# An LSTM scan of 1024 steps: input products from three bfloat16 parts, shorter sums for f and g, h0 in two float16 parts

**Trace summary.** The page is one execution under the profiler, slowest core; times in us unless marked ns, Lnnn a source line. Parts: engine busy times, 40 slices in busy tenths (PEclk is TensorE's granted clock), DMA queues, the critical chain, the costliest instruction groups (busy, mean ns, idle before and its releaser), DMA issues.

```text
span 1863.7 us, 123078 instructions
## 1 busy us (share of the span) xinstructions
PE 1848.1 (99%) x53210; PEld 1842.8 (99%) x53210; DVE 1329.0 (71%) x9825; ACT 920.8 (49%) x6645; POOL 5.8 (0%) x8
## 2 busy tenths in 40 slices
PE   8999999999999999999999999999999999999998
PEld 8999999999999999999999999999999999999997
DVE  5777777777777777777777777777777777777776
ACT  3445444555555554455454555444554445544543
POOL 1000000000000000000000000000000000000000
DMA  2000000000000000000000000000000000000000
GB/s 93 4 5 4 4 4 5 4 4 5 4 4 4 4 4 5 4 4 4 4 26 5 4 4 4 4 4 4 5 4 15 5 4 4 4 4 4 5 14 6
DMA packets 2241, 14.17 MB, mean 8 GB/s; under 512 B 416, under 2 KB 672, under 8 KB 1568
## 3 DMA queue, kind: packets, MB, share of 16 engines
q1 hardware_dynamic: 1696, 6.30, 0.9%
HBM read 4.20 MB, written 2.10 MB: 3 GB/s over the span
## 4 chain that ended last, share of the span: by engine, by line
PE 98%; DVE 1%; issue 0%; DMA 0%; ACT 0%; POOLq 0%; SPq 0%; POOL 0%; DVEq 0%
PE xw_ps L241 25%; PE o_ps L229 12%; PE i_ps L229 12%; PE f_ps L216 7%; PE f_ps L222 6%; PE g_ps L222 6%; PE g_ps L216 6%; PE o_ps L235 6%; PE i_ps L235 6%; PE o_ps L209 4%; PE i_ps L209 3%; PE f_ps L204 2%; PE g_ps L204 2%; PE g_ps L205 1%; PE f_ps L205 1%
## 5 line engine op out<-in xcount | busy, mean ns | idle before, releaser
L241 PE MATMUL xw_ps<-x_sb,wx_sb 128*128 128x32 f32 (+1 forms) x2016 | 616.5, 401 | 6.9 <-DVE wx_sb L366 6.9
L241 PEld LDWEIGHTS xw_ps<-x_sb,wx_sb 128*128 128x128 f32 x2016 | 505.9, 312 | 6.9 <-DVE wx_sb L366 6.9
L331 ACT ACTIVATE f_sum_ps<-f_sum_ps 128x4 f32<-128x4 f32 x1024 | 161.8, 158 | 668.6 <-DVE f_sum_ps L469 668.6
L229 PE MATMUL i_ps<-h_all,w_hi 128*128 128x2 f16 x4092 | 393.0, 165 | 0.0
L209 PEld LDWEIGHTS i_ps<-xw_sb,ident 128*128 128x128 bf16 x3072 | 372.9, 174 | 0.0
L469 DVE TENSOR_TENSOR_SCAN f_sum_ps<-sum_by,f_ps 128x12 f32<-128x12 f32 x1024 | 191.8, 187 | 242.2 <-PE f_ps L222 206.3
L229 PEld LDWEIGHTS i_ps<-h_all,w_hi 128*128 128x128 f16 x4092 | 266.2, 104 | 0.0
L491 DVE TENSOR_SCALAR low_by<-tanh_o 128x4 f32<-128x4 f32 x1024 | 176.4, 172 | 125.7
L216 PE MATMUL f_ps<-h_all,w_lo 128*128 128x2 f16 x4092 | 263.0, 169 | 1.9
L478 DVE SCALAR_TENSOR_TENSOR scan_plus<-f_sum_ps,c_half 128x4 f32<-128x4 f32 x1024 | 168.5, 165 | 121.6 <-ACT f_sum_ps L331 0.2
L222 PE MATMUL g_ps<-h_all,w_hi 128*128 128x4 f16 x4092 | 253.4, 168 | 0.0
(11 more groups left out here) (82 smaller groups left out, 4908.9 us busy)
## 6 DMA issues: line engine op xcount, KB each, us to landing
x_sb<-x_p SPq DMA_DIRECT2D x1, 1984.0 KB, 10.3
wx_sb<-w_x SPq DMA_DIRECT2D x1, 1024.0 KB, 5.2
wh_sb<-w_h SPq DMA_DIRECT2D x1, 1024.0 KB, 7.0
out_p<-out_sb SPq DMA_DIRECT2D x1, 1020.0 KB, 4.1
out_p<-out_sb SPq DMA_DIRECT2D x1, 512.0 KB, 2.9
out_p<-out_sb SPq DMA_DIRECT2D x1, 448.0 KB, 2.7
out_p<-out_sb SPq DMA_DIRECT2D x1, 68.0 KB, 1.6
x_sb<-x_p SPq DMA_DIRECT2D x1, 64.0 KB, 4.9
```

Source lines behind the costliest of these rows:

```text
L229: pe.matmul(ps[:, m, 0], w_tile(w, m, g, k), h_parts[:, 1, k], start=False, stop=False, skip_group_check=True)
L241: return pe.matmul(xw_ps[:, chunk * n * B:(chunk + 1) * n * B], w_tile(wx_sb, m, g, k), x_sb[:, ts, k, :], start=(k == 0), stop=(k == KD - 1))
L331: act.activation(tanh_f, f_sum, ACT.Tanh, scale=unscale_reg).then_inc(tanh_f_done, 1)
```

**Old kernel.**

| What | Value |
|---|---|
| Time, median of 3 (lowest to highest) | 1863.07 us (1862.89 to 1868.22) |
| The profiled execution: its own time, its span | 1865.5 us, 1863.7 us |
| Granted TensorE clock, as a share of full speed | 1.0 |
| Busy: PE, DVE, ACT | 1848.1 us (99%), 1329.0 us (71%), 920.8 us (49%) |
| The two fp32 input products of one step, on the chain | 0.47 us |
| The 32 fp32 input products at the start, 64 columns each | 7.09 us, from 6.94 |
| The chain that ended last | PE 98%, DVE 1% |

**Task.**

```python
xW = jnp.einsum('ntd,dg->ntg', x, Wx) + b        # x (2, 1024, 256), Wx (256, 1024)
c0 = jnp.zeros_like(h0)                          # h0 (2, 256)
def step(carry, xw_t):
    prev_h, prev_c = carry
    a = xw_t + prev_h @ Wh                       # Wh (256, 1024)
    i, f, o = sigmoid of the first three quarters of a
    g = jnp.tanh(a[:, 3 * Hdim:])
    next_c = f * prev_c + i * g
    next_h = o * jnp.tanh(next_c)
    return ((next_h, next_c), next_h)
out = x + hs
```

**Modification.**

- Input products: x and Wx are each cut into three bfloat16 parts (upper halves of the fp32 words, upper halves of the rest, the rest of that); all nine products of parts are added up. A chunk of 64 columns (two groups) takes 18 bfloat16 matmuls, six in each of three steps, so that 24 of 32 steps have six and 8 have none. Before: two fp32 matmuls of 32 columns in each step.
- The input sums' three parts are read in place (upper halves); VectorE cuts each half group with two operations in place of four. They are added to f and g in the same column as the high products, so that a sum has two elements and not three, and a scan of f or g 8 columns and not 12; TensorE adds them with three matmuls for f and for g in place of two.
- VectorE's operation that made 1 + tanh(o) in each step is gone: the scan of the low part of h forms it.
- The start: h0 becomes two float16 parts, and the first step's gates use float16 matmuls in place of 16 fp32 ones, through a scan of 48 elements; Wx, Wh and the bias are not halved any more (the tanhs of i, f and o take another scale); Wh arrives in two DMAs; the low part of Wh is made by VectorE, before by GpSimd; the rest of x is loaded once Wh has landed.

```diff
-            def put_beside(ps, g, u, start):
-                x = xw_sb[:, :, u // HALF, g, u % HALF]
-                pe.matmul(ps[:, :, 1:3], ident[:], x[:, :, 0:2], start=start, stop=False, skip_group_check=True)
-                return pe.matmul(ps[:, :, 2], ident[:], x[:, :, 2], start=False, stop=not start, skip_group_check=True)
...
+            def put(ps, g, r, u, start):
+                q = u // HALF
+                for part, sums in enumerate((upper(xw_whole[:, r, q]), upper(xw_left[:, q]), xw_rest[:, q])):
+                    x = sums.rearrange("p (m g) (u b) -> p m g u b", m=M, b=B)[:, :, g, u % HALF]
+                    mm = pe.matmul(ps, ident[:], x, start=(start and part == 0), stop=(not start and part == PARTS - 1),
+                                   skip_group_check=True)
+                return mm
...
+            def block_products(out, chunk, piece, first, last):
+                m, g = divmod(chunk, 4)
+                weights = (upper(wx_sb[:]), upper(wx_left[:]), wx_rest)
+                x = (upper(x_sb[:, LAG + first * U:LAG + last * U]), upper(x_left[:]), x_rest)
+                count = KD * PARTS * PARTS
+                for n in range(piece * count // SPREAD, (piece + 1) * count // SPREAD):
+                    k, parts = divmod(n, PARTS * PARTS)
+                    a, b = divmod(parts, PARTS)
+                    mm = pe.matmul(out, w_tile(weights[a], m, g, k), x[b][:, :, k], start=(n == 0), stop=(n == count - 1))
+                return mm
...
-                    mm = input_product(chunk, k, slice((r + AHEAD) * U + LAG, (r + AHEAD + 1) * U + LAG), U)
...
+                    mm = block_products(chunks_ps[:, chunk], chunk, piece, *blocks[j])
...
-            pool.wait_ge(w_hi_done, 2)
-            pool.tensor_tensor(w_lo[:], w_scaled[:], w_hi[:], ALU.subtract).then_inc(w_lo_done, 1)
...
+            for k in range(M):
+                dve.wait_ge(w_hi_done, k + 1)
+                dve.scalar_tensor_tensor(out=w_lo[:, k], in0=wh_sb[:, k], scalar=scale_w[:, 0:1], in1=w_hi[:, k],
+                                         op0=ALU.mult, op1=ALU.subtract).then_inc(w_lo_done, 1)
+            weights_rest(0, 0, 4 * H)
...
-                dve.tensor_tensor_scan(f_sums, sum_flat, f_cols, 0.0, ALU.mult, ALU.add).then_inc(f_sum_done, 1)
+                dve.tensor_tensor_scan(f_sums, flat(sum_by), f_cols, 0.0, ALU.mult, ALU.add).then_inc(f_sum_done, 1)
...
-            def open_o(t):
-                dve.wait_ge(tanh_o_done, t + 1)
-                dve.tensor_scalar(low_by[:, :, 2], o_tanh, 1.0, None, ALU.add).then_inc(h_hi_done, 1)
```

More of the change, by code:

```diff
@@ L19 @@
 AHEAD = 2
+BLOCK = 2
+PRODUCTS = 3
+SPREAD = 3
 LAG = 2
@@ L23 @@
 O, F, G, I = range(4)
-SLOTS = 4
 H_LOW = 2.0 ** 13
 W_TOP = 14
-X_PARTS = 3
+PARTS = 3
 LEAST = 2.0 ** -46
@@ L55, in lstm_residual @@
         wx_sb = sb("wx_sb", [P, KD, 4 * H])
+        wx_left = sb("wx_left", [P, KD, 4 * H])
+        wx_rest = sb("wx_rest", [P, KD, 4 * H], BF16)
+        x_left = sb("x_left", [P, BLOCK * U, KD, B])
+        x_rest = sb("x_rest", [P, BLOCK * U, KD, B], BF16)
         wh_sb = sb("wh_sb", [P, M, 4 * H])
@@ L60, in lstm_residual @@
         w_last = sb("w_last", [P, M, 2, H], F16)
[L61 removed]
         bias_sb = sb("bias_sb", [P, C])
[L63 to L64 removed]
+        all_max = sb("all_max", [P, M + 1])
+        all_top = sb("all_top", [P, M + 1])
+        tops = sb("tops", [P, 2])
         scale_w = sb("scale_w", [P, 1])
         scale_a = sb("scale_a", [P, 1])
[L67 to L69 removed]
+        scale_h0 = sb("scale_h0", [P, 1])
+        unscale = sb("unscale", [P, 2])
         xw_whole = sb("xw_whole", [P, R, 2, C, HALF * B])
[L71 removed]
+        xw_left = sb("xw_left", [P, 2, C, HALF * B])
+        xw_rest = sb("xw_rest", [P, 2, C, HALF * B], BF16)
         ident = sb("ident", [P, P], BF16)
[L73 removed]
+        h0_sb = sb("h0_sb", [P, N])
+        h0_low_scaled = sb("h0_low_scaled", [P, N])
+        first_by = sb("first_by", [P, 4 * N, 3])
+        first_sums = sb("first_sums", [P, 4 * N, 3])
         low_by = sb("low_by", [P, N, 4])
         h_all = sb("h_all", [P, 36], F16)
[L80 removed]
+        sum_by = sb("sum_by", [P, N, 2])
         h_ring = sb("h_ring", [P, U, M, B])
[L82 removed]
         c_half = sb("c_half", [P, N])
@@ L95, in lstm_residual, with flat, upper @@
         xw_ps = bank("xw_ps")
-        f_cols, g_cols = (a[:, 0:N * X_PARTS] for a in (f_bank, g_bank))
-        f_ps, g_ps = (a.rearrange("p (m b s) -> p m s b", m=M, s=X_PARTS) for a in (f_cols, g_cols))
+        def flat(columns):
+            return columns[:].rearrange("p n e -> p (n e)")
+        def upper(values):
+            return values.bitcast(BF16)[..., 1::2]
+        f_cols, g_cols = f_bank[:, 0:N * 2], g_bank[:, 0:N * 2]
+        f_ps, g_ps = (a.rearrange("p (m b s) -> p m s b", m=M, b=B) for a in (f_cols, g_cols))
         i_ps, o_ps = (a[:, 0:M * B].rearrange("p (m j b) -> p m j b", m=M, j=1) for a in (i_bank, o_bank))
-        f_sums = f_sum_bank[:, 0:N * X_PARTS]
-        f_sum = f_sums[:, 2::X_PARTS]
-        tanh_f = f_sum_bank[:, N * X_PARTS:N * (X_PARTS + 1)]
+        f_sums = f_sum_bank[:, 0:N * 2]
+        f_sum = f_sums[:, 1::2]
+        tanh_f = f_sum_bank[:, N * 2:N * 3]
         scan_out = c_bank[:, 0:N * 3]
         cell = c_bank[:, 2:N * 3:3]
-        tanh_c = tanh_c_bank[:, 0:N]
-        g_sums = tanh_c_bank[:, N:N * (1 + X_PARTS)]
-        g_sum = g_sums[:, 2::X_PARTS]
         scan_by = c_bank[:, N * 3:N * 6]
         scan_i = scan_by[:, 1::3]
+        tanh_c = tanh_c_bank[:, 0:N]
+        g_sums = tanh_c_bank[:, N:N * 3]
+        g_sum = g_sums[:, 1::2]
+        tanh_o = low_by[:, :, 1]
+        first_cols = o_bank[:, 0:4 * N * 3]
+        first_ps = first_cols.rearrange("p (g m b s) -> p g m s b", g=4, m=M, b=B)
+        blocks = [(r, min(r + BLOCK, R)) for r in range(AHEAD, R, BLOCK)]
+        chunks_ps = xw_ps[:, 0:C * AHEAD * UB].rearrange("p (c n) -> p c n", c=C)
         h_low_out = h_all[:, 0:N * 4]
         h_minus = h_all[:, 19:19 + N * 4]
+        h_high_out = h_minus[:, 2::4]
         h_parts = h_all[:].rearrange("p (s x) -> p s x", s=2)[:, :, 3:18:4].rearrange("p s (m b) -> p s m b", m=M)
@@ L132, in lstm_residual @@
         w_last_done = sem("w_last_done")
-        h0_scaled = sem("h0_scaled")
+        h0_high_done = sem("h0_high_done")
+        h0_done = sem("h0_done")
+        first_by_done = sem("first_by_done")
+        first_done = sem("first_done")
+        first_sums_done = sem("first_sums_done")
         cleared = sem("cleared")
@@ L137, in lstm_residual @@
         xw_read = sem("xw_read")
-        xw_part0_done = sem("xw_part0_done")
+        wx_left_done = sem("wx_left_done")
+        wx_rest_done = sem("wx_rest_done")
+        x_left_done = sem("x_left_done")
+        x_rest_done = sem("x_rest_done")
         xw_left_done = sem("xw_left_done")
-        xw_part1_done = sem("xw_part1_done")
+        sum_by_made = sem("sum_by_made")
         xw_cut = sem("xw_cut")
@@ L215, in low_weights, with both_parts @@
                     for m in range(M):
-                        pe.matmul(ps[:, m, 1], w_tile(w_lo, m, g, k), h_parts[:, 1, k],
-                                  start=False, stop=False, skip_group_check=True)
-            def both_parts(ps, g):
+                        mm = pe.matmul(ps[:, m, 1], w_tile(w_lo, m, g, k), h_parts[:, 1, k],
+                                       start=False, stop=False, skip_group_check=True)
+                return mm
+            def both_parts(ps, g, start=False):
                 for k in range(M):
@@ L222, in both_parts @@
                         mm = pe.matmul(ps[:, m, 0:2], w_tile(w_hi, m, g, k), h_parts[:, :, k],
-                                       start=False, stop=(k == M - 1), skip_group_check=True)
+                                       start=(start and k == 0 and m == 0), stop=(k == M - 1), skip_group_check=True)
                 return mm
@@ L237, in low_part, with input_product @@
                 return mm
-            def input_product(chunk, k, ts, n):
+            def input_product(out, chunk, k, first, last):
                 m, g = divmod(chunk, 4)
-                return pe.matmul(xw_ps[:, chunk * n * B:(chunk + 1) * n * B], w_tile(wx_sb, m, g, k),
-                                 x_sb[:, ts, k, :], start=(k == 0), stop=(k == KD - 1))
-            def step(r, u, inputs):
+                return pe.matmul(out, w_tile(wx_sb, m, g, k), x_sb[:, LAG + first * U:LAG + last * U, k, :],
+                                 start=(k == 0), stop=(k == KD - 1))
@@ L246, in step @@
+            def step(r, u):
                 t = r * U + u
-                u_next = (u + 1) % U
+                r_next, u_next = divmod(t + 1, U)
                 if u_next % HALF == 0:
                     pe.wait_ge(xw_cut, 2 * r + u // HALF + 2)
[L250 to L260, removed]
-                    mm = input_product(chunk, k, slice((r + AHEAD) * U + LAG, (r + AHEAD + 1) * U + LAG), U)
```

(201 more changed lines are left out.)

116 lines of the change are left out of this document (29 added, 87 removed).

**Effect.** Slower: a run takes 1.1% more time than it did.

The kernel with the change took 1882.16 us (median of five, 1881.72 to 1894.18) beside 1862.91 us for the kernel before: ratio 1.0108, interval 1.0078 to 1.0138. It is slower by 19 us.

A forecast was written before the change was run, and what follows sets the result against it. The prediction took the chain from one time step's h to the next step's gate products as the bound. From 1863.1 us it took 3.5 us for f's scan and 3.3 us for the start: 1856.3 us, range 1850.5 to 1861.5.

The forecast's parts named there:

- the overlap: TensorE's input products: they fill only its wait for h, so six bfloat16 ones (0.33 us, fp32 0.47) leave the step unchanged.
- the rewritten cuts: VectorE's cuts, with the removed opening of o: claimed to stand in its idle time, with no term in the sum.
- The scan of f: VectorE's sum of f, on the chain: 8 elements save about 4 ns, counted as 3.4 ns a step, 3.5 us in all.
- The start: Before the first recurrent product: GpSimd's w_lo (4.05 us) goes, VectorE makes it; product at 20.2 us, 3.3 us earlier.
- The rival to slower: TensorE's products: strided bfloat16 operands issue every 100 ns, 744 steps grow some 0.13 us, about 1953 us; chance of slower 0.06.

**Why the prediction was wrong.**

The prediction said 1856.3 us, 6.8 us less than before; measured was 1882.16 us, 19 us more. Its sum lacked the largest term.

**The main cause: a wait that the program order makes, 31 times 0.95 us, about 29 us.** The input products are now taken in blocks of 32 steps, and a wait for the last bfloat16 part of x stands ahead of the first product of a block. TensorE's program waits for it in step 3 of the 32, ahead of that step's recurrent matmuls. VectorE makes it in the same step, but behind both parts of h and the half cell (half of c, for the next step). So h was ready, but its matmuls stood behind products that this step's chain did not need. In the trace those steps took 2746 ns and the others 1799. With only VectorE's two cuts of x moved one step earlier the kernel took 1852.73 us, beside 1882.46 us for the change on the same chip: 29.7 us for the place of two operations, with TensorE's work unchanged. With the products moved one step later instead, it took 1852.78 us. And a wait of this kind put into the kernel before, once in 32 steps, added 26.6 us there.

The Trainium skill, in "PSUM — Partial Sum Buffer", section "Engine vs sequencer instructions", says that VectorE's queue is strictly first in, first out and that matmuls start in program order. The trace agrees: behind the wait at 903.93 us the recurrent matmuls came only after the six products, at 904.44 us, though their h was ready at 903.40, and on VectorE the last part of x (903.60) came behind the half cell (903.54).

**The step that failed** is the overlap: the prediction said that the products "fill only TensorE's wait for h", so that taking them apart "should leave the step as it is", and that the rewritten cuts "stand in VectorE's idle time". The cuts of x, which are new, it named nowhere in the steps and put at nothing. It weighed amounts of work against idle time. The amounts were right: six bfloat16 products were issued in 0.32 us (903.93 to 904.25), forecast 0.33 us. With the cuts of x earlier, steps with six products took 1788 ns and steps with none 1787, beside 1797 in the kernel before. What was left out is who waits for whom: the cut in VectorE's idle time starts after h, and the products in TensorE's idle time have to be over before h's matmuls. Idle time before h and idle time after h are not the same. The whole diff had both numbers (the lines printed above leave them out): `PRODUCTS = 3` for the first step with products and `t - 2` for the first cut of x, which puts the second cut into step 3 too.

**The scan of f** was put at 4 ns a step, from 191 ns at 16 elements and 187 at 12. These are two different forms: the first reads SBUF and writes float16 there, the second takes its sums from PSUM and writes them there. Within one form, 1023 scans of 8 elements took 182.6 us and 1023 of 12 took 191.2 (178 and 187 ns each in the view of groups), which is 2.1 ns an element. With 12 columns put back alone, beside 8 on the same chip, the kernel took 1859.64 us and not 1852.73: the term was 6.9 us, twice the 3.5 us of the forecast.

The Trainium skill, in "DVE: opcode table, instruction layouts, handler registers and perf-mode slots", section "6. Datapath and trigger behaviour", says that the built-in scan runs at half throughput. At the 0.96 GHz that the Trainium skill gives for VectorE in "Trainium Kernel Development and Optimization", section "NeuronCore Architecture", and taking one element a cycle as full throughput, an estimate is 2.1 ns an element; the measured 2.1 ns agrees.

**The start** was put at 3.3 us earlier, with the first recurrent product at 20.2 us. It came at 19.67 us, 3.84 us earlier than before, but the next scan waited 0.53 us for multipliers from GpSimd: 20.75 us where the kernel before had 24.03 us, 3.3 us net. That the 3.3 us came out is luck: the product was 0.53 us earlier than forecast, and a wait that the forecast did not have took as much back.

**The rival to slower** that was named, strided operands issuing every 100 ns, did not happen: the products followed each other every 0.05 us, and the time is longer for another reason. The sum as it should have been is -3.3 - 6.9 + 29.7 = +19.5 us; measured was +19.25 us. The two larger terms come from another group of runs than the +19.25. There the change stood 17.6 us over the kernel before, whose own median went from 1862.9 to 1870.2 us between groups, so an agreement within 2 us is all that can be claimed.

**What to carry to other kernels.**

When work is moved into an engine's idle time, write down for each new wait which operation of the same step the releaser stands behind in its own program, and what stands behind the waiter; where one engine's new work stands behind the step's result and another engine waits for it ahead of using that result, the chain of the step grows, however little work it is. In a profile look for waits that come rarely and last long: here 27 us of 1892, 31 times, decided a change in which the busy times of all three engines on the chain fell. And take the price of an element only from rows of one form.

**What the hardware showed that was not expected.**

Strided bfloat16 operands, upper halves of fp32 words, cost TensorE nothing that could be seen. The timeline of the change in its second profiled execution, with contiguous weights (wx_rest) first and strided ones (wx_sb) after:

```profile
900.31 0.22 PE L293 MATMUL xw_ps<-x_sb,wx_rest 128*128 128x64 bf16 x1
900.35 0.24 PE L293 MATMUL xw_ps<-x_left,wx_rest 128*128 128x64 bf16 x1
900.41 0.23 PE L293 MATMUL xw_ps<-x_rest,wx_rest 128*128 128x64 bf16 x1
900.46 0.24 PE L293 MATMUL xw_ps<-x_sb,wx_sb 128*128 128x64 bf16 x1
900.51 0.24 PE L293 MATMUL xw_ps<-x_left,wx_sb 128*128 128x64 bf16 x1
900.57 0.24 PE L293 MATMUL xw_ps<-x_rest,wx_sb 128*128 128x64 bf16 x1
```

Each follows the one before by 0.04 to 0.06 us, whatever its operands. (Of the parts of x, x_rest lies in pairs of neighbours and the upper halves two elements apart; an x wholly without gaps was not run.)

The ordinary steps of one and the same kernel took 1800 ns in one execution and 1787 in another, at a granted clock of 1.0 in both; single steps of the kernel before lie mostly near 1793 or near 1800. What decides between them was not found. The 13 ns are more than the 7 ns that the scan of f was worth, so kernels are to be compared at the same level.
